# Statistics, roots and bias additions reordered in the opening stage of a transformer layer with routed experts

### Which function is being tuned?

```python
mod = (_silu(c) @ wmod).reshape(16, 6, 1, -1)        # sa, ca, ga, sb, cb, gb
h = _layernorm(x) * (1 + ca) + sa                     # mean and root per token
# attention on h, per batch:
xn = _rms_norm(h, ln1_w)
q, k, v = xn @ Wq, xn @ Wk, xn @ Wv                   # 16 heads of 8
q, k = _normalize_kq(q), _normalize_kq(k)             # q * rsqrt(sum(q*q) + 1e-6) per head
attn = (einsum('bqhd,bkhd->bhqk', q, k) + bias) * scale
attn = softmax(where(causal, attn, -1e6))
y = einsum('bhqk,bkhd->bqhd', attn, v) @ Wo + h
y = relu(_rms_norm(y, ln2_w) @ W1) @ W2 + y
x = x + ga * y
x = x + gb * experts(_layernorm(x) * (1 + cb) + sb)
```

### What was edited?

VectorE takes the statistics of tiles 8 to 17 ahead of `x_hat(1)` and those of 18 to 31 where all 24 were. `layer_roots` is split: the moments of tiles 8 to 31 follow the statistics, and their roots go through the same eight steps as the norms of batch 0, two operations in each step. Nothing of them is left inside batch 0. There the third pair of additions goes ahead of batch 1's `normalize_qk` and of `x_hat(4)`. `sums(1, 1)` goes ahead of `x_hat(3)`, and GpSimd's `squares(1, 1)` ahead of `values(0, 0)`, behind a wait that the first sums have been read. ScalarE gets a wait for the second values ahead of `raw(2)`.

```diff
@@ GpSimd
             h_rows(2, 0)
+            pool.wait_ge(s["ss_ready"], 1)
+            squares(1, 1)
             values(0, 0)
-            squares(1, 1)
@@ ScalarE, sequence
                 exp(b, 1)
                 if not first:
                     context(b - 1, 1)
+                if first:
+                    act.wait_ge(s["v_ready"], 1)
                 if left >= 2:
                     raw(b + 2, par)
@@ VectorE, the end of layer_roots, now layer_moments
-                rsqrt(dve, st, rstd[:, r], var[:, r], st1[:, r], st2[:, r])
-                st.wait()
+            def rsqrt_both(pairs):
+                root = math.sqrt(0.375)
+                for y, a, t1, t2 in pairs:
+                    st(dve.tensor_scalar(y.bitcast(I32), a.bitcast(I32), -0.5, float(0x5f3759df), ALU.mult, ALU.add))
+                st.wait()
+                for y, a, t1, t2 in pairs:
+                    st(dve.tensor_tensor(t1, y, y, ALU.mult))
+                st.wait()
...
+                for y, a, t1, t2 in pairs:
+                    st(dve.scalar_tensor_tensor(y, t2, 1.5, y, ALU.add, ALU.mult))
+                st.wait()
+            def layer_parts(first, n):
+                return tuple(m[:, first:first + n] for m in (rstd, var, st1, st2))
@@ VectorE, sequence
                 add_pair(b, 0, guarded)
                 if first:
-                    layer_roots(8, NT - 8)
                     zero_bias(1)
                     add_pair(b, 1, guarded)
+                    zero_bias(2)
+                    add_pair(b, 2, guarded)
                 if left >= 1:
                     normalize_qk(b + 1, 1 - par)
                 if first:
                     x_hat(4)
-                    zero_bias(2)
-                    add_pair(b, 2, guarded)
@@ VectorE, opening
-            layer_roots(0, 8)
+            layer_moments(0, 8)
+            rsqrt_both([layer_parts(0, 8)])
             x_hat(0)
...
             dve.sem_inc(s["hm_ready"], 1)
+            dve.wait_ge(s["ld_x"], 48)
+            layer_stats(8, 10)
             x_hat(1)
...
             x_hat(2)
-            dve.wait_ge(s["ld_x"], 48)
-            layer_stats(8, NT - 8)
+            layer_stats(18, NT - 18)
+            layer_moments(8, NT - 8)
             sums(0, 0)
...
-            rsqrt(dve, st, rs[:, :], arg[:, :], nt1[:, :], nt2[:, :])
-            st.wait()
+            rsqrt_both([(rs[:, :], arg[:, :], nt1[:, :], nt2[:, :]), layer_parts(8, NT - 8)])
             dve.sem_inc(s["rs_done"], 1)
             normalize_qk(0, 0)
+            sums(1, 1)
             x_hat(3)
             q_heads(0, 0)
-            sums(1, 1)
```

More of the change, by code:

```diff
@@ L1495, in layer_stats, with layer_moments @@
                 st(last)
-            def layer_roots(first, n):
+            def layer_moments(first, n):
                 r = slice(first, first + n)
@@ L1510, in layer_roots @@
                 st.wait()
-                rsqrt(dve, st, rstd[:, r], var[:, r], st1[:, r], st2[:, r])
+            def rsqrt_both(pairs):
+                root = math.sqrt(0.375)
+                for y, a, t1, t2 in pairs:
+                    st(dve.tensor_scalar(y.bitcast(I32), a.bitcast(I32), -0.5, float(0x5f3759df), ALU.mult, ALU.add))
                 st.wait()
+                for y, a, t1, t2 in pairs:
+                    st(dve.tensor_tensor(t1, y, y, ALU.mult))
+                st.wait()
+                for y, a, t1, t2 in pairs:
+                    st(dve.scalar_tensor_tensor(t2, t1, root, a, ALU.mult, ALU.mult))
+                st.wait()
+                for y, a, t1, t2 in pairs:
+                    st(dve.scalar_tensor_tensor(t1, t2, -1.25 / root, t2, ALU.add, ALU.mult))
+                st.wait()
+                for y, a, t1, t2 in pairs:
+                    st(dve.scalar_tensor_tensor(y, t1, 1.875, y, ALU.add, ALU.mult))
+                st.wait()
+                for y, a, t1, t2 in pairs:
+                    st(dve.tensor_tensor(t1, y, y, ALU.mult))
+                st.wait()
+                for y, a, t1, t2 in pairs:
+                    st(dve.scalar_tensor_tensor(t2, t1, -0.5, a, ALU.mult, ALU.mult))
+                st.wait()
+                for y, a, t1, t2 in pairs:
+                    st(dve.scalar_tensor_tensor(y, t2, 1.5, y, ALU.add, ALU.mult))
+                st.wait()
+            def layer_parts(first, n):
+                return tuple(m[:, first:first + n] for m in (rstd, var, st1, st2))
             nqk = 2 * TPB * H
```

### What does the profiler show before the change?

How to read it: one execution, slowest core, us unless ns; L and a number is a source line. 1 busy time by engine, 2 the same in 40 slices (tenths; PEclk the granted TensorE clock), 3 DMA queues, 4 the chain that set the end, 5 groups by cost and what they waited for, 6 DMA issues and landing times.

```text
span 597.6 us, 16414 instructions
## 1 busy us (share of the span) xinstructions
PE 499.1 (84%) x4578; PEld 397.0 (66%) x4579; DVE 443.7 (74%) x1503; ACT 329.8 (55%) x757; POOL 395.8 (66%) x633
## 2 busy tenths in 40 slices
PE   3479999999999989878778852389889999999894
PEld 0146666666666666667656651288779989889783
DVE  5886888888888865778798889647665666666684
ACT  1246888788878965654555541356555656444200
POOL 6466666766676541367777777777777777777760
PEclk9977999999999997989988985589999999999898
DMA  7999900000000000531111115566655545545946
GB/s 206 291 312 277 277 2 1 0 0 0 0 0 2 3 1 2 158 106 61 60 56 60 55 60 174 149 171 182 171 167 139 141 131 147 147 132 143 412 167 211
DMA packets 84226, 71.34 MB, mean 119 GB/s; under 512 B 9944, under 2 KB 77752, under 8 KB 84168
## 3 DMA queue, kind: packets, MB, share of 16 engines
q1 hardware_dynamic: 66312, 48.04, 29.1%
q0 software_dynamic: 8192, 17.84, 8.1%
q10 hardware_dynamic: 9664, 4.79, 2.7%
HBM read 41.12 MB, written 32.65 MB: 123 GB/s over the span
## 4 chain that ended last, share of the span: by engine, by line
PE 42%; DVE 21%; issue 14%; SPq 8%; DVEq 5%; ACT 4%; DMA 4%; POOL 1%; ACTq 0%; POOLq 0%
PE PS L1134 8%; PE PS L1156 6%; SPq L482 5%; PE PS L1199 4%; PE PS L1211 4%; PE PS L1108 3%; DVE yidx L1974 3%; PE PS L1137 3%; PE PS L1161 2%; SPq L468 2%; DVEq L375 2%; PE PS L1185 2%; DVE YQ L1972 2%; ACT hid L865 2%; PE PS L1117 2%
## 5 line engine op out<-in xcount | busy, mean ns | idle before, releaser
L790 POOL DMA_INDIRECT ys<-YQ,yidx x128 | 123.2, 963 | 39.1 <-issue 34.2
L1553 DVE TENSOR_TENSOR L<-PS,BIAS 128x768 f32<-128x768 f32 x128 | 116.4, 950 | 31.3 <-PE PS L1137 28.7
L774 POOL DMA_INDIRECT xs<-YQ,posi x112 | 108.3, 967 | 44.4 <-issue 39.9
L838 ACT ACTIVATE PR<-L 128x768 f32<-128x768 f32 x128 | 105.4, 841 | 39.7 <-DVE L L1553 35.1
L1972 DVE SCALAR_TENSOR_TENSOR YQ<-PS,tag,YQ 128x128 f32 x192 | 67.2, 350 | 57.7 <-DVE yidx L1974 35.2
L1403 PE MATMUL PS<-BIAS,V 128*128 x384 | 76.5, 344 | 5.0 <-issue 2.9
L1403 PEld LDWEIGHTS PS<-BIAS,V 128*128 128x128 f32 x384 | 63.2, 195 | 13.4 <-issue 13.4
L1134 PE MATMUL PS<-YQ 32*128 32x256 f32 x512 | 62.5, 438 | 4.7 <-DVE L L1553 3.7
L1012 ACT ACTIVATE L<-PS 128x384 f32<-128x384 f32 x48 | 23.6, 491 | 71.9 <-PE PS L1403 67.6
L1134 PEld LDWEIGHTS PS<-YQ 32*128 32x128 f32 x512 | 30.2, 187 | 21.7 <-issue 15.5
L1211 PE MATMUL PS<-w2s,hid 128*128 128x128 f32 x256 | 34.1, 289 | 12.3 <-ACT hid L865 12.3
(11 more groups left out here) (324 smaller groups left out, 1130.8 us busy)
## 6 DMA issues: line engine op xcount, KB each, us to landing
PR<-xs SPq DMA_DIRECT2D x192, 72.0 KB
xs<-pad_row SPq DMA_DIRECT2D x1, 4608.0 KB, 24.8
xs<-pad_row SPq DMA_DIRECT2D x57, 72.0 KB, 20.4
YQ<-ys SPq DMA_DIRECT2D x8, 512.0 KB, 8.3
dist_rep<-dist_row SPq DMA_DIRECT2D x4, 768.0 KB, 7.8
X<-in_x ACTq DMA_DIRECT2D x4, 512.0 KB, 6.3
BIAS<-dist_rep SPq DMA_DIRECT2D x4, 512.0 KB, 7.2
gates<-mod_rows SPq DMA_DIRECT2D x2, 1024.0 KB, 9.5
```

Source lines behind the costliest of these rows:

```text
L774: pool.indirect_dma_start(out=xs, out_offset=bass.IndirectOffsetOnAxis(ap=posi[j][:, t * TOPK + k:t * TOPK + k + 1], axis=0), in_=ROWS[j][ ...
L790: pool.indirect_dma_start(out=ys, out_offset=bass.IndirectOffsetOnAxis(ap=yidx[:, n:n + 1], axis=0), in_=YQ[:, n * D:(n + 1) * D], in_offs ...
L838: act.activation(PR[u % 4][:, :], L[u % 2][:, :], ACT.Exp).then_inc(s["exp_done"], 1)
L1553: return dve.tensor_tensor(L[u % 2][:, :].rearrange("p (j w) -> p j w", j=2), PS[:, at:at + 2, 0:HW], BIAS[:, u, :].rearrange("p (j w) -> ...
```

### How long did it take before?

| what | value |
|---|---|
| time, median of 3 runs | 595.48 us (595.3 to 598.44) |
| profiled execution: its own time, its span | 599.7 us, 597.6 us |
| busy share PE, DVE, ACT, POOL | 84%, 74%, 55%, 66% |
| DVE busy, 22 to 30 us | 7.68 of 8.00 us |
| DVE busy, 35 to 47 us | 11.07 of 12.00 us |
| DVE busy, 47 to 59 us | 7.49 of 12.00 us |
| DVE busy, 59 to 71 and 71 to 83 us | 10.37 and 10.38 of 12.00 us |
| granted TensorE clock, 30 to 35, 35 to 47, 47 to 59, 59 to 71 us | 0.61, 0.88, 0.72, 1.00 |
| DMA share, 22 to 71 us | 0.99 to 1.18, 0.29 from 71 us |

### What happened to the run time?

New time over old: 1.0065, so slower.

| what | value |
|---|---|
| time before, median of 20 runs beside the change | 596.5 us (592.17 to 601.12) |
| time after, median of 20 runs | 600.18 us (597.94 to 604.69) |
| ratio after to before | 1.0065, 95% interval 1.0042 to 1.0087 |
| profiled execution after: its own time, its span | 600.73 us, 598.6 us |

What follows compares the result with a forecast made beforehand. VectorE was taken to bound the opening; near-cancelling effects before the first root, then gains in batch 0, net 1.2 to 1.3 us carried to the end, gave 594.2 us, range 592.0 to 596.3.

Steps and rivals of the forecast that it cites:

- The pace of the later batches is unchanged, and only its start counts: Later batches repeat at an unchanged pace; a gain when batch 1 reaches that pace is carried unchanged to the end.
- The statistics fit the idle stretch: In the opening, ten of 24 tile statistics, 1.97 us, fit VectorE's 2.16 us idle stretch before 18.18.
- The moments cost 1.37 us in their new place: Ahead of the first root, moments of 24 tiles replace the moved statistics and take 1.37 us, so 0.6 us is saved.
- The paired roots lose 0.8 us, and the first normalisation lands within 0.3 us: A second small operation in each of eight root steps, about 0.1 us each; first normalisation within 0.3 us of before.
- The second pair starts near 38.6 us: In batch 0, the second pair of additions starts near 38.6 instead of 40.50, 1.9 us earlier; TensorE delivers scores from 38.04.
- The third pair fits ahead of the normalisation, which does not move, and the fourth pair starts near 45.4 us: Third pair of additions ends where batch 1's normalisation started before, 42.24; fourth pair starts near 45.4 instead of 46.71.
- by 41.5: In batch 0, the third pair of additions follows the second by 41.5 us.
- ends about 42.4: In batch 0, the third pair of additions ends about 42.4 us, just where batch 1's normalisation started before (42.24).
- The clock may add or take a microsecond: TensorE's clock, low from 47 to 59 us before, may add or take a microsecond.
- GpSimd's norms for batch 2 come 1 us earlier: GpSimd's norms for batch 2 come about 1 us earlier, as its second squares stand ahead of the values.

### Why was the prediction wrong?

The change was to bring 1.2 to 1.3 us; it cost 3.9 us (ratio 1.0065, 1.0042 to 1.0087). The main cause, the largest single one found, is the place of the third pair of additions in batch 0, ahead of batch 1's normalisation: TensorE's list stops at transposes that need the normalisation. Put ahead on the kernel before, with nothing else changed, it made the time 1.0029 times that of before (1.0004 to 1.0053), 1.7 us more. Put back behind, with the rest of the change left in, it left 1.0011 (0.9978 to 1.0044; 1.0036 by the medians), 1.5 to 3.2 us less than the whole change. That is between two fifths and four fifths of the loss. The rest is spread over the longer opening and the moved squares: with the third pair and the roots both put back the kernel still took 1.0032 (1.0005 to 1.0059), 1.9 us more. The opening is longer by 3.0 us, of which 1.5 us are left at the second pair.

**The pace of the later batches is unchanged, and only its start counts.** This held. A batch takes 12.19 us after and 12.18 before; the pace starts 3.34 us later (71.90 against 68.56), and nine batches on the lag is still 3.32 us.

**The statistics fit the idle stretch.** This held: ten tiles took 2.03 us and left 0.15 us of wait.

**The moments cost 1.37 us in their new place.** Failed in size: they took 3.0 us. A duration was carried from a stretch where GpSimd did other things to one where GpSimd ran its squares and modulation. Small operations with two inputs ended 0.04 to 0.07 us after the GpSimd operation beside them and took 1.05, 0.76 and 0.60 us instead of 0.2. With GpSimd's squares of batch 1 moved away and the sums behind them, the 128x24 product of the second root step took 0.17 us instead of 1.02. The Trainium skill, "SBUF — State Buffer", section "Who interferes with whom", says that a VectorE instruction with two inputs in SBUF contends with a GpSimd instruction that reads SBUF, since its second input comes through a read interface that both use, and it calls the shared pair of ports an exclusive lock. By that rule these waits were to be foreseen, and the trace agrees, with those 1.02 and 0.17 us.

**The paired roots lose 0.8 us, and the first normalisation lands within 0.3 us.** Failed: from the first root step to the normalisation it took 3.75 us instead of 2.18, 0.7 us for the pairing (as estimated) and 0.85 us for the wait for the second squares, which the change itself had moved there. With the later start of the sums (28.41 instead of 26.75) the first normalisation came at 33.42 instead of 30.40, 3.0 us late. Of these, 0.47 us is a later start of GpSimd's first modulation behind a transfer (17.89 instead of 17.42), which varies from trace to trace (17.42 to 18.45 over nine).

**The second pair starts near 38.6 us.** Failed by the same 3 us and a little more: it started at 42.00. The step took the scores' start in the old order, 38.04, and added 0.56 us; but the scores started 2.94 us later with the opening, at 40.98, and the additions 1.02 us behind them. Since the moments and roots (3.3 us) no longer stand in front of it, only 1.5 us of the 3.0 were left there, and VectorE waited 1.77 us for the scores. Putting the roots alone back made the first normalisation 2.55 us earlier and the second pair 0.95 us, and the time 1.0046 (1.0015 to 1.0077): no cure while the third pair stood ahead.

**The third pair fits ahead of the normalisation, which does not move, and the fourth pair starts near 45.4 us.** This is the step that failed most. The normalisation started at 45.86 instead of 42.24: 1.50 us from the later second pair and 2.12 us from the third pair in front of it, with 0.27 us of its wait for scores. It also took 1.34 us instead of 0.75, beside GpSimd's squares of batch 2. TensorE takes its list in order: the transposes of batch 1 stand ahead of batch 0's next products and of the fourth pair's scores, so it stood for 2.46 us with those behind it. The fourth pair started at 51.45 instead of 46.71. The sum had set a zero here on the strength of a start of the second pair, 38.6 us, that was itself 3.4 us off. Its "by 41.5" and "ends about 42.4" also fit together only if 41.5 is the second half of the pair: a pair takes 1.82 us, and one that started at 41.5 would end at 43.3. With no lengthening of the opening at all, the third pair ahead moved the normalisation from 42.24 to 44.12, stopped TensorE for 2.13 us and the fourth pair came at 49.38. There the moments and roots still stood ahead of the second pair. A kernel with these gone from batch 0 and the opening on time was not run. An estimate from the traces: less the 3.02 us of the opening, the second pair would start at 38.98 and the normalisation at 42.84, 0.6 us late. So the third pair might have been cheap had the opening not grown; this is not shown.

**The clock may add or take a microsecond.** Too small in size, and not tied to the order of the lists. In the kernel before the granted clock was 0.51 from 48 to 55 us, with TensorE busy throughout. In the kernel after it was 0.50 from 48 to 51 us, behind the stop, and 0.50 again from 55 to 57. From 40 to 60 us it averaged 0.83 in both, so the low clock moved ahead of the fourth pair and did not become longer; at this clock the third pair ahead cost 1.5 to 1.9 us of the stretch from second pair to steady pace. With five unused products that fill the stop, the clock stayed at 1.00, the stretch shrank from 29.90 to 27.43 us, and the time from 1.0065 to 1.0025 (1.0001 to 1.0049), though nothing useful ran earlier. The Trainium skill, "TensorE: Matmul & The Clock Gate", section "Part 1: The HAM clock gate (the "warmup" mystery)", says that the number of products that run at the lower clock differs between runs of one kernel. The one kernel traced twice here shows no such difference in that stretch: with the squares put back it took 27.68 and 27.71 us, with a granted clock of 0.50 from 46 to 49 and from 47 to 50 us.

**GpSimd's norms for batch 2 come 1 us earlier.** Failed: they started at 49.06 instead of 46.26, since the whole chain of batch 1 had moved. With the stop filled VectorE waited 1.42 us for them.

What stays open: the parts do not add up cleanly. With roots and third pair both put back the trace shows the pace 0.61 us late, but the time is 1.0032 (1.0005 to 1.0059), 1.9 us. With the squares put back and the third pair ahead, two traces show the pace at 68.33 and 68.86 us, as early as before (68.56), but the time is 1.0043 (1.0011 to 1.0075), 2.6 us; where these are lost is not known. One trace holds one course of the clock, that of the kernel before belongs to an execution 3.2 us over its median, and the timed intervals are about as wide as the parts. That the third pair's place costs time is shown by the kernel that moved nothing else. That it is the larger part rests on one comparison of times, with the pair put back (1.5 to 3.2 us), and on the stops and fourth pairs in the traces.

### What carries over to other kernels?

Before an operation is moved ahead of another on one engine, find which in-order list waits for the one that now comes later, and what else stands behind that wait: here 1.8 us of additions ahead of a 0.75 us normalisation stopped TensorE for 2.1 to 2.5 us, with a granted clock of 0.50 behind the stop. A duration read from one stretch holds in another only if the other engine beside it does the same there; 0.2 us became 1.05 beside GpSimd. And two changes in one, each priced with the other's gain, are best tried singly: the third pair's move alone was a loss of its own. Last, one trace of each kernel is not enough to size a loss of 4 us when executions spread over 9 us: it shows which wait grew, and the timed runs of single edits show what it costs.

### What did the runs show of the hardware?

In all five traces with the third pair ahead and the stop left open (1.87, 1.87, 1.96, 2.13 and 2.46 us), the granted clock was at 0.50, the lower of the two levels (1.2 GHz of 2.4), within 1.1 us of the end of the stop. Yet such a stop is neither enough nor needed. The kernel before stood for 1.83 us until 41.60 and kept 1.00 until 48 us; then it fell to 0.50 with stops of only 0.61 and 0.43 us in the two microseconds before. Work without any use, 2.42 us of products whose result nobody reads, went with a clock of 1.00 from 30 to 62 us and a stretch 2.5 us shorter.

Even a shape as small as 128x24 waits for the whole GpSimd operation beside it, so its cost is that of the other engine's operation and not its own: 1.02 us beside GpSimd's squares, 0.17 us with GpSimd idle. A 128x256 normalisation pays too, 1.34 and 1.63 us instead of 0.75, and there TensorE was waiting for it.
